# Graph attention on eight cores: reciprocals widened by GpSimd or VectorE and turned by TensorE, in place of a spread by narrow products

## The chip, the cores and the metric

The kernel runs on 8 cores of one Trainium2 chip. Each core has two of the sixteen graphs and a copy of all the weights, and no core talks to another. The metric is the device time of the slowest core in microseconds. Five engines of a core appear below: TensorE (PE, with its weight loads as PEld), VectorE (DVE), ScalarE (ACT), GpSimd (POOL) and SyncE (SP), which issues most DMAs.

## The reference

A layer of masked attention over 512 nodes with 8 heads of 32 columns, ReLU, an output product, a residual and a layer norm without scale or shift:

```python
q, k, v = heads(x @ Wq), heads(x @ Wk), heads(x @ Wv)      # NH = 8, DK = 32
scores = einsum('bhnd,bhmd->bhnm', q, k) / sqrt(32)
scores = where(adj, scores, -inf)
attn = softmax(scores, axis=-1)
out = einsum('bhnm,bhmd->bhnd', attn, v)                   # back to (b, n, 256)
x = layernorm(x + relu(out) @ Wo)                          # x: (16, 512, 256) f32
```

The division by the softmax sum is done late: ReLU of (unnormalised product) times 1/sum is the same, since the sums are positive.

## The kernel before, in words

Everything is written out by hand for each engine, with semaphores between them; the order of the work on an engine is the order in its block of the program. A core does graph b = 0 and then b = 1. For each graph there are 32 steps s: two groups g of four heads, and in a group four tiles t of 128 nodes by four heads h. What a step does:

- TensorE: `scores` (L294) makes 128 nodes x 512 scores in one of three banks of `sc_ps`, three steps ahead (AHEAD = 3); `turn` (L319) turns the probabilities of step s in four 128x128 pieces, by the identity, into a bank of `tr_ps`.
- VectorE: `mask_and_min` (L765) adds the mask and takes the row minimum of the negated scores, into one of 8 slots of `probs`.
- ScalarE: `exp` (L655) turns them into probabilities, and its accumulator leaves the row sums in `den`.
- `copy_turned` takes the turned probabilities from `tr_ps` to `probs_t`, on ScalarE for even steps (L665), on VectorE for odd ones (L780).

Between the steps TensorE has other work at fixed places: products for q, k (L325) and v (L350), `attend` (L372), which multiplies the turned probabilities with v into `av_ps` by products with 32 columns of weights, one head in each 32 partitions, and the output product (L422, and L451 and L456 in the last group).

The work around the change is the reciprocal of the softmax sums. In `av_ps` the partitions are the 32 columns of four heads and the free axis is the 512 nodes; the sums lie the other way, nodes on partitions, one column for each (tile, head). So they must be turned and repeated over 32 partitions. Before: `invert` (L798, VectorE) writes `rden`, 128x16; `spread_rden` (L363, TensorE) runs for each of the 16 columns a product whose weights are that column repeated 32 times and whose moving operand is the identity, so 16 products (32 instructions in the trace) fill a bank of `work_ps`; `copy_rden` (L690, ScalarE) takes it to `rden_t`, and `relu` (L815, VectorE) multiplies with it. GpSimd in `split_relu` (L1012, L1014) parts the result in a high and a low half for the output product.

The last group of graph 1 is cut in three parts (PARTS: tiles 0 and 1, tile 2, tile 3), so that its end can be pipelined: `invert_part` (L807), `spread_part` (L414), `attend_part` (L399), `copy_part_rden` (L695), `relu_part` (L822). Between them VectorE does the residual and statistics of the last tiles (L851, L858, L865, L867, L872), and GpSimd the layer norm of graph 0 (L1037, L1039, four times L1042) and the inverse roots for graph 1 (L1046).

`s_recip` counts the reciprocals, `s_spread` the spreads, `s_rden` the copies, `s_relu` the ReLUs; names with `s_t_` are those of the three parts.

Of the kernel before, what the change touches and what calls it, by code (L numbers as in the profile page):

```python
# [28 lines left out]
P = 128  # L29
# [4 lines left out]
def build(nc, x, x_t, adj, wq, wk, wv, wo, out):  # L34
    B, N, D = x.shape
    NH, DK = 8, D // 8
    NT = N // P
    DT = D // P
    HG = P // DK
    NG = NH // HG  # L40
    GS = NT * HG
# [6 lines left out]
    LAST_G = NG - 1  # L48
# [9 lines left out]
    with ExitStack() as ctx:  # L58
        def sb(name, shape, dt=F32):
            return ctx.enter_context(nc.sbuf_tensor(name, shape, dt))  # L60

        def sem(name):
            return ctx.enter_context(nc.semaphore(name))
# [6 lines left out]
        ident = sb("ident", [P, P])  # L70
# [18 lines left out]
        rden = sb("rden", [P, NG, GS])  # L89
        rden_t = sb("rden_t", [P, NG, N])  # L90
# [18 lines left out]
        work_ps = psum("work_ps", [P, 2, N])  # L109
# [21 lines left out]
        s_copied_v = sem("s_copied_v")  # L131
        s_av = sem("s_av")
        s_recip = sem("s_recip")
        s_spread = sem("s_spread")
        s_rden = sem("s_rden")
        s_relu = sem("s_relu")
# [18 lines left out]
        s_out = sem("s_out")  # L155

        s_t_recip = sem("s_t_recip")
        s_t_spread = sem("s_t_spread")
        s_t_rden = sem("s_t_rden")
        s_t_av = sem("s_t_av")  # L160
# [13 lines left out]
        def cols(t):  # L174
            return slice(t * P, (t + 1) * P)
# [23 lines left out]
        def nodes(p):  # L199

            return slice(PARTS[p][0] * P, PARTS[p][1] * P)
# [84 lines left out]
        def _(pe):  # L286
# [68 lines left out]

            def spread_rden(b, g):

                pe.wait_ge(s_recip, 2 * b + g + 1)
                dst = spread_bank(b, g)
                for t in range(NT):  # L360
                    for h in range(HG):
                        s = t * HG + h
                        last = pe.matmul(dst[h * DK:(h + 1) * DK, cols(t)],  # L363
                                         rden[:, g, s:s + 1].broadcast_to([P, DK]), ident[:],
                                         start=True, stop=True)
                last.then_inc(s_spread, 1)

            def attend(b, g, ms):
# [34 lines left out]

            def spread_part(p):

                pe.wait_ge(s_t_recip, p + 1)
                if p:

                    pe.wait_ge(s_t_rden, p)
                lo, hi = PARTS[p]  # L410
                for t in range(lo, hi):
                    for h in range(HG):
                        s = t * HG + h
                        last = pe.matmul(work_ps[h * DK:(h + 1) * DK, 1, cols(t - lo)],  # L414
                                         rden[:, LAST_G, s:s + 1].broadcast_to([P, DK]), ident[:],
                                         start=True, stop=True)
                last.then_inc(s_t_spread, 1)

            def project_out(t, dst):
# [60 lines left out]
            for b in range(B):  # L480
                first, last = b == 0, b == B - 1
# [166 lines left out]
        def _(act):  # L648
# [34 lines left out]
                         work_ps[:, bank, :]).then_inc(s_vc, 1)  # L683

            def copy_rden(b, g):
                if b:

                    act.wait_ge(s_relu, 2 * b - 1 + g)
                act.wait_ge(s_spread, 2 * b + g + 1)
                act.copy(rden_t[:, g, :], spread_bank(b, g)).then_inc(s_rden, 1)  # L690

# [13 lines left out]
            for b in range(B):  # L705
                first, last = b == 0, b == B - 1
# [46 lines left out]
        def _(dve):  # L753
# [39 lines left out]
            def invert(b, g):  # L793
                if b:

                    dve.wait_ge(s_spread, 2 * b - 1 + g)
                dve.wait_ge(s_exped, STEPS * b + GS * (g + 1))
                dve.reciprocal(rden[:, g, :], den[:, g, :]).then_inc(s_recip, 1)  # L798

            def invert_part(p):  # L800

                lo, hi = PARTS[p]
                if p == 0:
                    dve.wait_ge(s_spread, 2)
                dve.wait_ge(s_exped, STEPS + GS + HG * hi)
                sums = slice(HG * lo, HG * hi)
                dve.reciprocal(rden[:, LAST_G, sums], den[:, LAST_G, sums]).then_inc(s_t_recip, 1)  # L807

            def relu(b, g):
                dve.wait_ge(s_rden, 2 * b + g + 1)  # L810
# [97 lines left out]
            for b in range(B):  # L908
                first, last = b == 0, b == B - 1
# [73 lines left out]
        def _(pool):  # L983
# [8 lines left out]
            def make_mask(t):  # L992
                if t == 0:
                    pool.wait_ge(s_adj1, 16)

                pool.wait_ge(s_masked, GS + HG * (t + 1))
                start_met(pool.tensor_scalar(mask[:, t, :], adj_in[:, t, :], 0.0, NEG_EDGE, ALU.is_equal,  # L997
                                             ALU.mult)).then_inc(s_mask, 1)

            def split_x(c):  # L1000
# [4 lines left out]
                pool.tensor_tensor(xt_lo[:, 1, c, :], xt_in[:, c, :], xt_hi[:, 1, c, :].bitcast(F32),  # L1005
                                   ALU.subtract).then_inc(s_xlo, 1)

            def split_relu(n):

                g = n % NG  # L1010
                pool.wait_ge(s_relu, n + 1)
                start_met(pool.tensor_copy(relu_hi[:, g, :], relu_t[:, g, :])).then_inc(s_rhi, 1)  # L1012
                pool.wait_ge(s_rhi, n + 1)
                pool.tensor_tensor(relu_lo[:, g, :], relu_t[:, g, :], relu_hi[:, g, :].bitcast(F32),  # L1014
                                   ALU.subtract).then_inc(s_rlo, 1)
# [9 lines left out]
            for c in range(DT):  # L1025
                split_x(c)
            split_w("o")
            for t in range(NT):
                make_mask(t)
            split_relu(0)  # L1030
            split_relu(1)

            pool.wait_ge(s_y, 2)
            split_relu(2)
# [42 lines left out]
```

## Time and profile before

| | us |
|---|---|
| median of 2 runs | 108.5 (108.33 to 108.67) |
| the profiled execution, its own time | 109.31 |
| its span on the slowest core (core 4) | 106.9 |
| spans of the eight cores | 104.3 to 106.9 |
| TensorE, VectorE, ScalarE, GpSimd busy in that span | 96.5, 82.8, 74.2, 30.2 |

The span runs from the first to the last instruction of a core; the 2.4 us beside it in the execution's own time lie around the program. Busy times of TensorE are modelled at their ends, so what counts below is the chain of waits and the times at which instructions start. The granted TensorE clock was 0.990 to 0.997 of full speed on all cores.

### The profile page before, as it was taken

How to read it: one execution, taken by the hardware profiler on the slowest of the kernel's cores; microseconds unless marked ns; L12 is line 12 of the kernel's file. 1: busy time of each engine (PE TensorE's matmuls, PEld its weight loads, DVE VectorE, ACT ScalarE, POOL GpSimd, SP SyncE). 2: the span in 40 equal slices, each digit the busy share in tenths (PEclk: the TensorE clock that was granted, in tenths of full speed). 3: DMA queues.
4: the chain of work that ended last, by engine and by line, in shares of the span. 5: the costliest groups of instructions: out<-in, count | busy, mean ns of one | idle time of the engine just before them, and what ended most of it. 6: DMA issues, size and time to landing. Idle time of an engine off the chain costs nothing.

```text
span 106.9 us, 2354 instructions; the slowest of 8 cores (104.3 to 106.9 us)
## 1 busy us (share of the span) xinstructions
PE 96.5 (90%) x803; PEld 69.5 (65%) x803; DVE 82.8 (77%) x221; ACT 74.2 (69%) x182; POOL 30.2 (28%) x35
## 2 busy tenths in 40 slices
PE   5899769999989999999999999999999999999810
PEld 2235428889778888637998663798886638689600
DVE  1135699999899798596999790999999949959461
ACT  4210325999898999964999886799998577684000
POOL 2000460006940000941567000700000003699220
PEclk9999999999999999999999999999999999999998
DMA  2769728898786799950056950000000060000522
GB/s 53 169 184 300 264 53 201 204 199 238 163 199 140 182 339 270 256 136 0 0 117 145 206 126 0 0 9 0 0 0 0 6 198 1 0 6 0 196 98 98
DMA packets 9322, 12.72 MB, mean 119 GB/s; under 512 B 1120, under 2 KB 4704, under 8 KB 9312
## 3 DMA queue, kind: packets, MB, share of 16 engines
q1 hardware_dynamic: 9168, 12.46, 44.4%
q8 instruction: 6, 0.10, 0.4%
q10 hardware_dynamic: 144, 0.13, 0.4%
q14 instruction: 4, 0.03, 0.1%
HBM read 5.24 MB, written 1.05 MB: 59 GB/s over the span
## 4 chain that ended last, share of the span: by engine, by line
PE 65%; DVE 14%; DMA 6%; ACT 5%; issue 5%; SPq 1%; POOLq 1%; POOL 1%; DVEq 1%
PE tr_ps L319 21%; PE sc_ps L294 12%; PE av_ps L372 10%; DMA w_in<-in_L_gnn_Wk 6%; DVE probs L765 5%; PE work_ps L325 5%; PE work_ps L350 5%; DVE probs_t L780 3%; PE work_ps L363 3%; ACT probs L655 3%; PE av_ps L399 2%; DVE mask L771 2%; PE work_ps L422 1%; PE work_ps L336 1%; PE sc_ps L465 1%
## 5 line engine op out<-in xcount | busy, mean ns | idle before, releaser
L655 ACT ACTIVATE probs<-probs,row_min 128x512 f32<-128x512 f32 x64 | 46.1, 723 | 6.5 <-DVE row_min L765 6.4
L765 DVE CUSTOM_DVE_ANT_0 probs<-sc_ps,mask 128x512 f32<-128x512 f32 x63 | 42.3, 686 | 4.6 <-PE sc_ps L294 3.3
L319 PE MATMUL tr_ps<-ident,probs 128*128 128x128 f32 x256 | 38.8, 274 | 2.3 <-DVE probs_t L780 1.2
L319 PEld LDWEIGHTS tr_ps<-ident,probs 128*128 128x128 f32 x256 | 30.9, 140 | 9.4 <-DVE probs_t L780 2.4
L294 PE MATMUL sc_ps<-stacks 96*128 96x512 f32 x60 | 27.4, 457 | 0.0
L665 ACT COPY probs_t<-tr_ps 128x512 f32<-128x512 f32 x33 | 19.0, 578 | 6.4 <-PE tr_ps L319 6.2
L780 DVE COPY probs_t<-tr_ps 128x512 f32<-128x512 f32 x31 | 21.3, 686 | 1.4 <-PE tr_ps L319 1.4
L294 PEld LDWEIGHTS sc_ps<-stacks 96*128 96x128 f32 x60 | 11.3, 189 | 6.0 <-issue 4.8
L997 POOL TENSOR_SCALAR mask<-adj_in 128x512 bf16<-128x512 int32 x4 | 7.7, 1927 | 17.8 <-DMA adj_in<-in_adj 11.9
L655 ACT ACTIVATION_READ_ACCUMULATOR probs<-probs,row_min 128x1 f32 x64 | 12.3, 193 | 0.0
L372 PE MATMUL av_ps<-probs_t,v_sb 128*32 128x512 f32 x96 | 11.5, 596 | 0.0
L1012 POOL CAST xt_hi<-relu_t 128x512 fp32r<-128x512 f32 x3 | 1.8, 610 | 29.5 <-DVE relu_t L815 29.5
L465 PE MATMUL sc_ps<-warm 128*128 128x512 bf16 x13 | 6.0, 617 | 1.2 <-DVE warm L887 1.2
L372 PEld LDWEIGHTS av_ps<-probs_t,v_sb 128*32 128x32 f32 x96 | 2.7, 109 | 4.3 <-issue 4.3
L765 DVE DVE_READ_ACCUMULATOR2_ANT row_min<- 128x1 f32 x64 | 5.3, 82 | 0.0
L350 PE MATMUL work_ps<-w_hi,xt_hi 128*128 128x256 f32 x16 | 5.2, 323 | 0.0
L790 DVE TENSOR_TENSOR qk_parts<-work_ps,qk_parts 128x512 fp32r<-128x512 f32 x6 | 4.1, 684 | 1.3 <-ACT qk_parts L678 1.3
L336 PE MATMUL work_ps<-xt_hi,w_hi 128*128 128x512 f32 x8 | 4.3, 535 | 0.8 <-DVE w_hi L880 0.5
L987 POOL CAST w_hi<-w_in 128x512 fp32r<-128x512 f32 (+1 forms) x3 | 1.6, 536 | 11.6 <-DMA w_in<-in_L_gnn_Wk 10.3
L1042 POOL TENSOR_SCALAR w_in<-v_sb,mean_var,rstd 128x256 f32<-128x256 f32 x4 | 4.8, 1222 | 0.2 <-POOL rstd L1039 0.2
L815 DVE SCALAR_TENSOR_TENSOR relu_t<-av_ps,rden_t 128x512 f32<-128x512 f32 x3 | 2.1, 689 | 3.6 <-PE av_ps L372 3.6
L350 PE MATMUL work_ps<-w_lo,xt_hi 128*128 128x256 f32 x16 | 4.5, 281 | 0.0
(109 smaller groups left out, 129.1 us busy)
## 6 DMA issues: line engine op xcount, KB each, us to landing
stacks<-qk_parts SPq DMA_DIRECT2D x48, 128.0 KB, 2.5
xt_in<-in_x_t SPq DMA_DIRECT2D x4, 256.0 KB, 3.0
adj_in<-in_adj SPq DMA_DIRECT2D x4, 256.0 KB, 8.2
x_res<-in_x SPq DMA_DIRECT2D x2, 512.0 KB, 4.7
adj_in<-in_adj SPq DMA_DIRECT2D x1, 1024.0 KB, 9.1
out<-w_in SPq DMA_DIRECT2D x1, 512.0 KB, 3.4
out<-adj_in SPq DMA_DIRECT2D x3, 128.0 KB, 1.7
w_in<-in_L_gnn_Wq SPq DMA_DIRECT2D x2, 128.0 KB, 5.6
```

The costliest lines, as they stand in the source:

```text
L294: pe.matmul(sc_ps[:, bank(b, s), :], stacks[:, 0, HG * g + h, cols(t)], stacks[:, 1, HG * g + h, :], start=True, stop=True).then_inc(s_sco ...
L319: last = pe.transpose(tr_ps[:, s % 2, cols(m)], probs[:, s % SLOTS, cols(m)], ident[:])
L325: last = pe.matmul(dst, wp[:, which, c, cols(g)], xp[:, b, c, :], start=(c == 0 and n == 0), stop=(c == DT - 1 and n == 2))
L336: pe.matmul(dst, w_hi[:, which, c, cols(g)], xt_hi[:, 0, c, :], start=(c == 0), stop=False)
L350: last = pe.matmul(work_ps[:, bank, i * D:(i + 1) * D], xp[:, b, c, cols(t)], wp[:, 2, c, :], start=(n == 0), stop=(n == 3 * DT - 1))
L372: last = pe.matmul(av_ps[h * DK:(h + 1) * DK, :], v_sb[:, b, m, c0:c0 + DK], probs_t[g][:, h, m, :], start=(m == 0), stop=(m == NT - 1))
L465: pe.matmul(sc_ps[:, 0, :], warm[:, :P], warm[:], start=True, stop=True)
L655: act.activation(probs[:, s % SLOTS, :], probs[:, s % SLOTS, :], ACT.Exp, bias=row_min[:, s:s + 1], scale=-1.0, accum_out=den[:, g, HG * t ...
L665: act.copy(probs_t[g][:, h, :, cols(t)], tr_ps[:, s % 2, :].rearrange("p (m n) -> p m n", m=NT)).then_inc(s_copied_a, 1)
L765: start_met(dve.tensor_tensor_reduce(probs[:, s % SLOTS, :], scored(b, s), mask[:, t, :], 1.0, 3.0e38, ALU.add, ALU.min, row_min[:, s:s + ...
L780: dve.tensor_copy(probs_t[g][:, h, :, cols(t)], tr_ps[:, s % 2, :].rearrange("p (m n) -> p m n", m=NT)).then_inc(s_copied_v, 1)
L997: start_met(pool.tensor_scalar(mask[:, t, :], adj_in[:, t, :], 0.0, NEG_EDGE, ALU.is_equal, ALU.mult)).then_inc(s_mask, 1)
```

## The change

The reciprocals are no longer spread by narrow products. An elementwise copy first widens them on their own partitions: `rden_t` (128 x 512) gets each of the 16 reciprocals 32 times side by side. TensorE then turns `rden_t` in four 128x128 pieces by the identity, as it turns probabilities, into the same bank of `work_ps`; ScalarE copies that back over `rden_t` as before. The new copy is `widen` on GpSimd for three of the four groups, and a `tensor_copy` on VectorE inside `invert_part` for each part of the last group. A new semaphore stands between copy and TensorE (`s_wide`, `s_t_wide`); their declarations are left out here.

```diff
--- before.py
+++ after.py
@@ -355,14 +357,10 @@
 
             def spread_rden(b, g):
 
-                pe.wait_ge(s_recip, 2 * b + g + 1)
+                pe.wait_ge(s_wide, 2 * b + g + 1)
                 dst = spread_bank(b, g)
                 for t in range(NT):
-                    for h in range(HG):
-                        s = t * HG + h
-                        last = pe.matmul(dst[h * DK:(h + 1) * DK, cols(t)],
-                                         rden[:, g, s:s + 1].broadcast_to([P, DK]), ident[:],
-                                         start=True, stop=True)
+                    last = pe.transpose(dst[:, cols(t)], rden_t[:, g, cols(t)], ident[:])
                 last.then_inc(s_spread, 1)
 
             def attend(b, g, ms):
@@ -403,17 +401,13 @@
 
             def spread_part(p):
 
-                pe.wait_ge(s_t_recip, p + 1)
+                pe.wait_ge(s_t_wide, p + 1)
                 if p:
 
                     pe.wait_ge(s_t_rden, p)
                 lo, hi = PARTS[p]
                 for t in range(lo, hi):
-                    for h in range(HG):
-                        s = t * HG + h
-                        last = pe.matmul(work_ps[h * DK:(h + 1) * DK, 1, cols(t - lo)],
-                                         rden[:, LAST_G, s:s + 1].broadcast_to([P, DK]), ident[:],
-                                         start=True, stop=True)
+                    last = pe.transpose(work_ps[:, 1, cols(t - lo)], rden_t[:, LAST_G, cols(t)], ident[:])
                 last.then_inc(s_t_spread, 1)
 
             def project_out(t, dst):
@@ -683,9 +677,6 @@
                          work_ps[:, bank, :]).then_inc(s_vc, 1)
 
             def copy_rden(b, g):
-                if b:
-
-                    act.wait_ge(s_relu, 2 * b - 1 + g)
                 act.wait_ge(s_spread, 2 * b + g + 1)
                 act.copy(rden_t[:, g, :], spread_bank(b, g)).then_inc(s_rden, 1)
 
@@ -793,7 +784,7 @@
             def invert(b, g):
                 if b:
 
-                    dve.wait_ge(s_spread, 2 * b - 1 + g)
+                    dve.wait_ge(s_wide, 2 * b - 1 + g)
                 dve.wait_ge(s_exped, STEPS * b + GS * (g + 1))
                 dve.reciprocal(rden[:, g, :], den[:, g, :]).then_inc(s_recip, 1)
 
@@ -801,10 +792,15 @@
 
                 lo, hi = PARTS[p]
                 if p == 0:
-                    dve.wait_ge(s_spread, 2)
+                    dve.wait_ge(s_wide, 2)
+                    dve.wait_ge(s_relu, 2)
                 dve.wait_ge(s_exped, STEPS + GS + HG * hi)
                 sums = slice(HG * lo, HG * hi)
                 dve.reciprocal(rden[:, LAST_G, sums], den[:, LAST_G, sums]).then_inc(s_t_recip, 1)
+                dve.wait_ge(s_t_recip, p + 1)
+                dve.tensor_copy(rden_t[:, LAST_G, nodes(p)].rearrange("p (s d) -> p s d", d=DK),
+                                rden[:, LAST_G, sums].unsqueeze(2).broadcast_to([P, HG * (hi - lo), DK])
+                                ).then_inc(s_t_wide, 1)
 
             def relu(b, g):
                 dve.wait_ge(s_rden, 2 * b + g + 1)
@@ -1005,6 +1001,14 @@
                 pool.tensor_tensor(xt_lo[:, 1, c, :], xt_in[:, c, :], xt_hi[:, 1, c, :].bitcast(F32),
                                    ALU.subtract).then_inc(s_xlo, 1)
 
+            def widen(b, g):
+
+                if b:
+                    pool.wait_ge(s_relu, 2 * b - 1 + g)
+                pool.wait_ge(s_recip, 2 * b + g + 1)
+                pool.tensor_copy(rden_t[:, g, :].rearrange("p (s d) -> p s d", d=DK),
+                                 rden[:, g, :].unsqueeze(2).broadcast_to([P, GS, DK])).then_inc(s_wide, 1)
+
             def split_relu(n):
 
                 g = n % NG
@@ -1025,10 +1029,14 @@
             for c in range(DT):
                 split_x(c)
             split_w("o")
-            for t in range(NT):
+            widen(0, 0)
+            for t in range(NT - 1):
                 make_mask(t)
             split_relu(0)
+            make_mask(3)
+            widen(0, 1)
             split_relu(1)
+            widen(1, 0)
 
             pool.wait_ge(s_y, 2)
             split_relu(2)
```

**TensorE, graph 1, around step 22.** Before (L294 scores, L319 turn, L363 the spread, L372 attend, L414 and L399 the spread and attend of the first part):

```order
L294 MATMUL sc_ps<-stacks 128x512
L319 MATMUL tr_ps<-ident,probs 128x128 x4
L363 MATMUL work_ps<-ident,rden 32x128 x16
L294 MATMUL sc_ps<-stacks 128x512
L319 MATMUL tr_ps<-ident,probs 128x128 x4
L372 MATMUL av_ps<-probs_t,v_sb 32x512 x12
```

The same rows now:

```order
L296 MATMUL sc_ps<-stacks 128x512
L321 MATMUL tr_ps<-ident,probs 128x128 x4
L363 MATMUL work_ps<-ident,rden_t 128x128 x4
L296 MATMUL sc_ps<-stacks 128x512
L321 MATMUL tr_ps<-ident,probs 128x128 x4
L370 MATMUL av_ps<-probs_t,v_sb 32x512 x12
```

Sixteen narrow products became four wide ones in the same place.

**GpSimd, from the masks of graph 1 to the last split.** Before, with what each waits for:

```order
L997 TENSOR_SCALAR mask<-adj_in 128x512 [waits s_masked,s_adj1,s_const]
L997 TENSOR_SCALAR mask<-adj_in 128x512 [waits s_masked,s_const] x3
L1012 CAST xt_hi<-relu_t 128x512 [waits s_relu,s_const]
L1014 TENSOR_TENSOR xt_lo<-relu_t,xt_hi 128x512 [waits s_rhi]
L1012 CAST xt_hi<-relu_t 128x512 [waits s_relu,s_const]
L1014 TENSOR_TENSOR xt_lo<-relu_t,xt_hi 128x512 [waits s_rhi]
```

The same stretch now:

```order
L1009 COPY rden_t<-rden 128x512 [waits s_recip]
L993 TENSOR_SCALAR mask<-adj_in 128x512 [waits s_masked,s_adj1,s_const]
L993 TENSOR_SCALAR mask<-adj_in 128x512 [waits s_masked,s_const] x2
L1016 CAST xt_hi<-relu_t 128x512 [waits s_relu,s_const]
L1018 TENSOR_TENSOR xt_lo<-relu_t,xt_hi 128x512 [waits s_rhi]
L993 TENSOR_SCALAR mask<-adj_in 128x512 [waits s_masked,s_const]
L1009 COPY rden_t<-rden 128x512 [waits s_recip]
L1016 CAST xt_hi<-relu_t 128x512 [waits s_relu,s_const]
L1018 TENSOR_TENSOR xt_lo<-relu_t,xt_hi 128x512 [waits s_rhi]
L1009 COPY rden_t<-rden 128x512 [waits s_recip,s_relu]
```

Three copies came in, and the fourth mask now stands behind the first split.

**VectorE, behind the last copy of turned probabilities.** Before:

```order
L780 COPY probs_t<-tr_ps 128x4x128 [waits s_turned]
L822 SCALAR_TENSOR_TENSOR relu_t<-av_ps,rden_t 128x128 [waits s_t_av,s_t_rden]
L807 RECIPROCAL rden<-den 128x4 [waits s_exped]
L851 TENSOR_TENSOR adj_in<-sc_ps,x_res 128x256 [waits s_t_y,s_xres]
L858 BN_STATS stats<-adj_in 128x6 [waits s_t_z]
```

Now:

```order
L771 COPY probs_t<-tr_ps 128x4x128 [waits s_turned]
L818 SCALAR_TENSOR_TENSOR relu_t<-av_ps,rden_t 128x128 [waits s_t_av,s_t_rden]
L799 RECIPROCAL rden<-den 128x4 [waits s_exped]
L801 COPY rden_t<-rden 128x128 [waits s_t_recip]
L847 TENSOR_TENSOR adj_in<-sc_ps,x_res 128x256 [waits s_t_y,s_xres]
L854 BN_STATS stats<-adj_in 128x6 [waits s_t_z]
```

The copy of the third part stands between the reciprocal and the residual sums; those of the first two parts stand behind their reciprocals in the same way.

## Rows read from the trace of the kernel before

**Rows 1.** The page: shares of the chain that ended last, by engine.

```profile
PE 65%; DVE 14%; DMA 6%; ACT 5%; issue 5%; SPq 1%; POOLq 1%; POOL 1%; DVEq 1%
```

**Rows 2.** Chain that ended last: start us, us, what (x counts instructions).

```profile
42.92 0.44 PE tr_ps L319 x4
43.36 1.01 PE work_ps L363 x32
44.37 0.86 PE av_ps L372 x8
...
49.67 0.23 PE sc_ps L294
...
58.60 1.00 PE av_ps L372 x8
...
83.13 1.01 PE work_ps L363 x32
84.14 0.43 PE sc_ps L294
...
89.94 0.57 PE work_ps L414 x16
...
93.47 0.43 PE sc_ps L456 x2
...
94.58 0.36 PE work_ps L414 x8
```

**Rows 3.** VectorE timeline: start us, us, what, [idle before <-releaser].

```profile
48.94 0.69 DVE L815 SCALAR_TENSOR_TENSOR relu_t<-av_ps,rden_t 128x512 f32<-128x512 f32 x1 [1.02 <-PE av_ps L372]
...
66.62 0.69 DVE L815 SCALAR_TENSOR_TENSOR relu_t<-av_ps,rden_t 128x512 f32<-128x512 f32 x1 [2.62 <-PE av_ps L372]
...
88.33 0.69 DVE L765 CUSTOM_DVE_ANT_0 probs<-sc_ps,mask 128x512 f32<-128x512 f32 x1 [1.51 <-PE sc_ps L294]
```

**Rows 4.** VectorE timeline, reciprocals of the first and the third group.

```profile
39.84 0.25 DVE L798 RECIPROCAL rden<-den 128x16 f32<-128x16 f32 x1
...
78.81 0.24 DVE L798 RECIPROCAL rden<-den 128x16 f32<-128x16 f32 x1
```

**Rows 5.** Groups by line and form: busy us, mean ns | idle before.

```profile
L997 POOL TENSOR_SCALAR mask<-adj_in 128x512 bf16<-128x512 int32 x4 | 7.7, 1927 | 17.8 <-DMA adj_in<-in_adj 11.9 <-DVE row_min L765 5.8
...
L1012 POOL CAST xt_hi<-relu_t 128x512 fp32r<-128x512 f32 x3 | 1.8, 610 | 29.5 <-DVE relu_t L815 29.5
...
L880 DVE TENSOR_SCALAR w_hi<-w_in 128x256 fp32r<-128x256 f32 x2 | 0.6, 290 | 3.7 <-DMA w_in<-in_L_gnn_Wq 3.7
```

**Rows 6.** VectorE timeline, the last group.

```profile
86.63 0.18 DVE L807 RECIPROCAL rden<-den 128x8 f32<-128x8 f32 x1
...
92.58 0.42 DVE L822 SCALAR_TENSOR_TENSOR relu_t<-av_ps,rden_t 128x256 f32<-128x256 f32 x1
...
96.43 0.69 DVE L780 COPY probs_t<-tr_ps 128x512 f32<-128x512 f32 x1 [1.42 <-PE tr_ps L319]
...
97.24 0.17 DVE L807 RECIPROCAL rden<-den 128x4 f32<-128x4 f32 x1
...
99.49 0.17 DVE L867 TENSOR_SCALAR var_eps<-mean_var 128x2 f32<-128x2 f32 x1
...
101.20 0.41 DVE L872 TENSOR_SCALAR adj_in<-adj_in,mean_var,rstd 128x256 f32<-128x256 f32 x1
```

**Rows 7.** GpSimd timeline, the last group.

```profile
94.09 4.84 POOL L1042 TENSOR_SCALAR w_in<-v_sb,mean_var,rstd 128x256 f32<-128x256 f32 x4 [0.18 <-POOL rstd L1039]
99.75 0.72 POOL L1046 TENSOR_TENSOR rstd<-var_eps,minus_half 128x2 f32<-128x2 f32 x1 [0.81 <-DVE var_eps L867]
```

**Rows 8.** Both timelines near 15 us: a VectorE operation inside one of GpSimd.

```profile
15.04 1.27 POOL L989 TENSOR_TENSOR w_lo<-w_in,w_hi 128x512 fp32r<-128x512 f32 x1
...
15.20 1.39 DVE L771 TENSOR_SCALAR mask<-adj_in 128x512 bf16<-128x512 int32 x1
...
17.12 0.41 DVE L771 TENSOR_SCALAR mask<-adj_in 128x512 bf16<-128x512 int32 x1
```

More of the change, by code:

```diff
@@ L133, in build @@
         s_recip = sem("s_recip")
+        s_wide = sem("s_wide")
         s_spread = sem("s_spread")
@@ L157, in build @@
         s_t_recip = sem("s_t_recip")
+        s_t_wide = sem("s_t_wide")
         s_t_spread = sem("s_t_spread")
```

## The prediction

> **What bounds the kernel now.** I read the chain that ended last first. TensorE holds 65% of it [rows 1]; through most of both graphs it is TensorE piece by piece with hardly a gap. The pieces of interest are those of the spread: each of the three whole ones lasts 1.01 us, the first part 0.57 us, the second 0.36 us [rows 2]; the third part (4 products like the second) I take at 0.36 us too. All of these lie on TensorE's own queue where TensorE is what is waited for. Then I read VectorE's timeline behind each of the three whole spreads, to see whether a lead of TensorE is worth something: there VectorE sits idle 1.02 us and 2.62 us for the product with v, and 1.51 us for scores [rows 3]. So a spread that ends earlier lets VectorE start earlier, as long as the lead is smaller than these gaps. Last come the timelines of VectorE and GpSimd in the last group [rows 6, 7], since VectorE gets new work there.
>
> **TensorE: what is saved.** Four turned pieces of 128x128 take 0.44 us on the chain when they stand among other wide work (L319 at 42.92 [rows 2]). The naive gain for a whole group is 1.01 - 0.44 = 0.57 us. But narrow products (32 columns of weights) and wide ones don't follow one another for nothing. Eight instructions of the product with v take 0.86 us behind the narrow spread (44.37) and 1.00 us behind wide turns (58.60): the first narrow product after wide ones pays 0.14 us. Scores take 0.43 us behind narrow work (84.14) and 0.23 us behind wide (49.67): the return costs 0.20 us [rows 2]. So what the spread leaves behind depends on its neighbours:
> - Groups 1 and 2 (turn, spread, product with v): the spread had paid the entry, and now the product with v pays it. 1.01 - 0.44 - 0.14 = 0.43 us each, 0.86 us.
> - Group 3 (turn, spread, scores; the v product comes later): the spread was a narrow island and now both edges are gone. 1.01 + 0.43 - 0.44 - 0.23 = 0.77 us.
> - Part 1 of the last group, two pieces in place of eight products: 0.57 - 0.22 - 0.14 = 0.21 us. Parts 2 and 3, one piece in place of four: 0.36 - 0.11 - 0.14 = 0.11 us each.
>
> The sum is 0.86 + 0.77 + 0.21 + 0.22 = 2.06 us. Bounds: if no entry had to be paid by the product with v, each of the five that I charged 0.14 gives it back, 0.70 us more, so 2.76 us. Below, a turned piece could cost as much as four narrow products only if these pieces ran slower than those of the probabilities, and nothing in their shape differs; the low end of the range comes from waits.
>
> **Does the lead arrive?** VectorE's gaps are 1.02, 2.62 and 1.51 us against leads of 0.43, 0.43 and 0.77 us in their own groups [rows 3], so each lead passes whole to VectorE. From there the stretch up to the next gap moves as one block: every row in it waits for TensorE, VectorE or ScalarE, and these are all early by the same amount. The GpSimd splits wait for VectorE's ReLU and move too. The DMAs that bring the stacks of graph 1 wait for scores and splits, and so move as well.
>
> **GpSimd: three widening copies.** No row shows GpSimd copying with a repeated element. The nearest are a cast of the same 128x512 at 0.61 us and the mask, an int32 compare and multiply, at 1.93 us [rows 5]; I take 0.7 us, as a copy is nearest to the cast, and keep 1.93 as the other end. The first reciprocal ends at 40.09 (39.84 + 0.25) and TensorE comes to the spread at 43.36: cover 3.3 us. The third ends at 79.05 and is needed at 83.13: cover 4.1 us [rows 2, 4]; the second has more. GpSimd is idle at all three places, except that the first copy now stands ahead of the masks; before the first of these GpSimd sat idle 11.9 us for the adjacency [rows 5], so a copy of 0.7 us inside that idle time delays none of them. The fourth mask moves behind the first split (a cast and a subtraction on a ReLU that started at 48.94 [rows 3]); it comes out a split later at worst and is needed only 12 steps into graph 1. Cost of all this: nothing, at either end of the bound. The new waits (TensorE on the copy instead of on the reciprocal; the next reciprocal on the copy) are all met early.
>
> **VectorE: three copies in the last group.** The nearest row is a one-source operation within SBUF of 128x256 at 0.29 us (L880 [rows 5]). I take 0.29 us for part 1 and 0.20 us for parts 2 and 3, each with 0.03 us for the wait on its own reciprocal.
> - Part 1: behind the reciprocal at 86.63, in the gap of 1.51 us that ends at 88.33. The gap shrinks by 0.77 us to 0.74 us, and 0.32 us fit in. Free.
> - Part 2: ahead of the ReLU at 92.58 [rows 6]. VectorE has no gap from 88.33 to there, so its lead of 0.86 + 0.77 = 1.63 us falls to about 1.4 us. The ReLU ended at 93.0 and now ends at 91.6; TensorE asks for it at L456, at 93.47 before, with a lead of 1.63 + 0.21 = 1.84 us at 91.63. Just met: free, but with nothing left over.
> - Part 3: behind the reciprocal at 97.24. VectorE's copy at 96.43 waited for TensorE, whose lead is then 1.95 us, so that reciprocal moves to 95.29 and ends at 95.46, and the copy wants to start at 95.49. GpSimd at that time does the layer norm of graph 0, four operations of 1.21 us from 94.09 on [rows 7], now from 92.46 on: the third lies at 94.88 to 96.09. Here a row warns. Near 15 us a VectorE mask operation, one source and within SBUF, took 1.39 us instead of 0.41 us; it began while GpSimd was in an operation that ended at 16.31, and itself ended at 16.59 [rows 8]. It was held until GpSimd let go. If the copy is held so, it runs from 96.09 to about 96.29 instead of ending at 95.69. From the end of the old reciprocal (97.41) to the end of the variance at L867 (99.66) VectorE needed 2.25 us, so that now ends at 98.54; GpSimd's root takes 0.09 + 0.72 us more [rows 7], to 99.35. VectorE wants it for L872, at 101.20 before, at 99.14 now (lead 2.06). It waits 0.24 us. If the copy of part 2 has also pushed GpSimd by its 0.2 us, up to 0.45 us. I take 0.3 us. Without a hold the root is there at 98.75 and nothing is lost.
>
> On whether this copy is of the kind that is held, the rows only show that a mask operation and not the PSUM readers beside it were stretched. The Trainium skill (SBUF — State Buffer, "Who interferes with whom") says that a VectorE copy in a two-port mode and any GpSimd operation lock each other out for whole instructions. It adds elsewhere (Vector Engine (DVE) Microarchitecture Reference, 5.1) that a one-source operation that reads one element 32 times did run in that mode, which is this copy's pattern. By that rule the time is the forecast's; without it, the rival's just below.
>
> The gain is 2.06 - 0.3 = 1.76 us: the profiled execution's 109.31 us would be 107.55, and its span 105.1. The median of the two runs, 108.5, lies 0.8 us under that execution; the change is the same in both, so I predict **106.75 us**, 1.6% less. This case's own range is 106.3 to 107.1.
>
> **Rivals.**
> - *No hold.* The third copy runs beside GpSimd. Gain 2.06 us, 106.45. For it: the reciprocal at 97.24 ran beside the layer norm in 0.17 us [rows 6, 7]; against it: rows 8.
> - *The edges cost nothing.* The 0.14 us belong to something else than narrow behind wide, so 2.76 us come out, less 0.3: 106.05. Against it stand the two equal products of rows 2.
> - *The lead of groups 1 and 2 is used up.* Between the gaps VectorE and ScalarE are almost full, and a hidden limit (a probability slot, the third bank of scores) could hold the middle of the kernel where it was. Then 0.86 us go: gain 0.9, 107.6. Against it: each gap is larger than its lead, and after 66.62 VectorE starts on TensorE's word.
> - *Two holds.* GpSimd's four operations follow one another without a gap, and the copy may not get in between the third and the fourth. It ends at 97.5, the variance at 99.75, the root at 100.56 against a need at 99.14: 1.45 us lost, gain 0.6, 107.9.
> - *Slower: GpSimd's widening is slow.* If reading one element over and over throws GpSimd off its pace, TensorE waits at each spread. The waits are (w - 3.3) and (w - 4.1) for a copy of w us; they eat the gain at w = 4.6, and at w = 5.5, with the second group also late, the time is 110.6. Against it: its longest operation of this size is 1.93 us [rows 5].
>
> **How the numbers follow.** Forecast 0.47, no hold 0.18, edges free 0.12, lead used up 0.12, two holds 0.07, slow GpSimd 0.04. 2% is 2.17 us, about what a measurement of this kernel can tell from no change; the bound is 106.33. Below it lie the edges-free case, half of the no-hold case and a fifth of the forecast's, for its spread: 0.12 + 0.09 + 0.09 = 0.30. Slower by over 2% is the last rival alone, 0.04; the rest, 0.66, is within 2%. The range takes in all but the outer tenths: from 106.0 (edges free) to 107.8 (lead used up, with its spread).
>
> **What the profile of the changed kernel would show.** The turned pieces of the spread at 0.44 us a group; the product with v behind them at 1.00 us for eight instructions; scores behind the third at 0.23 us. GpSimd's widening under 2 us, and TensorE not waiting for it. VectorE's gaps before the two ReLUs shortened by some 0.4 us, the one before 88 us by 0.8 us and filled by a copy of 0.3 us. The third copy stretched to some 0.8 us inside the layer norm, and a short wait of L868 (L872 before) for GpSimd. The forecast is wrong if TensorE waits at a spread, if VectorE's gaps vanish, or if the second or third copy is stretched well past 1 us.

## The result and the profile after

The changed kernel takes 0.985 of the time before (95% interval 0.981 to 0.990): at 108.4 us that is 1.6 us less (1.1 to 2.1). The forecast was 1.76 us. The total lies near it, but three terms are not as forecast, and they cancel in part: a hold that cost 0.3 us in the forecast didn't happen; a later end of the last output transfer, of which the prediction says nothing, takes back 1.0 us of the span; and the time beside the span, which the prediction kept as it was, fell by 0.4 us.

The page after, engines and the chain's shares:

```profile
PE 92.5 (88%) x691; PEld 66.9 (64%) x691; DVE 82.4 (78%) x224; ACT 74.6 (71%) x182; POOL 32.3 (31%) x38
...
PE 66%; DVE 12%; DMA 9%; issue 5%; SPq 2%; ACT 1%; POOLq 1%; POOL 1%; DVEq 0%
```

112 TensorE instructions are gone, and three were added on VectorE and on GpSimd. The chain that ended last, core 7 (start us, us, what; L321 is the turn, L370 the product with v, L296 the scores, L410 and L397 spread and product with v of the parts):

```profile
42.40 0.44 PE work_ps L363 x4
42.84 0.99 PE av_ps L370 x8
43.83 0.43 PE sc_ps L296
...
81.30 0.44 PE work_ps L363 x4
81.73 0.23 PE sc_ps L296
...
87.33 0.22 PE work_ps L410 x2
87.55 1.86 PE av_ps L397 x32
...
90.64 0.56 PE sc_ps L450 x2
...
91.87 0.11 PE work_ps L410
91.98 1.01 PE av_ps L397 x32
```

Set beside [rows 2]: the spread is down from 1.01 to 0.44 us, the product with v behind it up from 0.86 to 0.99 us, scores behind the third spread down from 0.43 to 0.23 us. To compare the two executions I take times from the first spread on, since what lies before it waits for the first loads and differs from core to core by some us. Scores behind the first group's product: 43.83 - 42.40 = 1.43 us after, 1.01 + 0.86 = 1.87 us before [rows 2]: 0.44 us won. The same for VectorE's waits, with the rows that answer to [rows 3]:

```profile
47.55 0.69 DVE L811 SCALAR_TENSOR_TENSOR relu_t<-av_ps,rden_t 128x512 f32<-128x512 f32 x1 [0.57 <-PE av_ps L370]
...
64.78 0.69 DVE L811 SCALAR_TENSOR_TENSOR relu_t<-av_ps,rden_t 128x512 f32<-128x512 f32 x1 [2.18 <-PE av_ps L370]
...
84.65 0.18 DVE L799 RECIPROCAL rden<-den 128x8 f32<-128x8 f32 x1
84.87 0.29 DVE L801 COPY rden_t<-rden 128x256 f32<-128x256 f32 x1
85.72 0.69 DVE L756 CUSTOM_DVE_ANT_0 probs<-sc_ps,mask 128x512 f32<-128x512 f32 x1 [0.55 <-PE sc_ps L296]
```

The gaps shrank from 1.02, 2.62 and 1.51 us to 0.57, 2.18 and 0.55 us, and the last one took in the first widening copy. Counted from the first spread, the second ReLU comes 66.62 - 43.36 - (64.78 - 42.40) = 0.88 us earlier, the scores at 88.33 come 1.65 us earlier. GpSimd's widening copies:

```profile
L1009 POOL COPY rden_t<-rden 128x512 f32<-128x512 f32 x3 | 1.8, 611 | 20.8 <-DVE rden L789 20.8
```

0.61 us each, as the cast; no TensorE instruction waits for one. The end of the last group, VectorE's timeline, with two rows of GpSimd's: the third of its layer norm operations and its inverse root:

```profile
89.88 0.23 DVE L801 COPY rden_t<-rden 128x128 f32<-128x128 f32 x1
...
90.02 0.42 DVE L818 SCALAR_TENSOR_TENSOR relu_t<-av_ps,rden_t 128x256 f32<-128x256 f32 x1
...
93.93 1.22 POOL L1050 TENSOR_SCALAR w_in<-v_sb,mean_var,rstd 128x256 f32<-128x256 f32 x1
...
94.62 0.23 DVE L801 COPY rden_t<-rden 128x128 f32<-128x128 f32 x1
...
96.94 0.17 DVE L863 TENSOR_SCALAR var_eps<-mean_var 128x2 f32<-128x2 f32 x1
...
97.19 0.72 POOL L1054 TENSOR_TENSOR rstd<-var_eps,minus_half 128x2 f32<-128x2 f32 x1 [0.84 <-DVE var_eps L863]
...
98.28 0.40 DVE L868 TENSOR_SCALAR adj_in<-adj_in,mean_var,rstd 128x256 f32<-128x256 f32 x1
...
101.43 0.40 DVE L868 TENSOR_SCALAR adj_in<-adj_in,mean_var,rstd 128x256 f32<-128x256 f32 x1
```

The third copy (94.62) starts 0.69 us into a GpSimd operation and is done 0.30 us before that ends. It takes 0.23 us like the second one (89.88), which meets none of these long operations, and GpSimd's takes 1.22 us as before; so neither is stretched, and the same holds on all eight cores. The last VectorE instruction starts 59.03 us after the first spread. In the kernel before, core 4, it is this one:

```profile
104.35 0.40 DVE L872 TENSOR_SCALAR adj_in<-adj_in,mean_var,rstd 128x256 f32<-128x256 f32 x1
```

That is 104.35 - 43.36 = 60.99 us after the first spread: **1.96 us won** by then. But the end of the span moves less. SyncE's wait for the last output transfer (in total, times, longest), in the kernel before (core 4) and in the changed one:

```profile
SPq L58 <- DMA out<-adj_in: 1.8, 1, 1.8
```

```profile
SPq L58 <- DMA out<-adj_in: 2.7, 1, 2.7
```

From the end of the last VectorE instruction to the end of the span it is 2.15 to 2.24 us on the eight cores before and 3.05 to 3.37 us after. The queues that moved something from 104.3 us to the end (packets, MB, share), kernel before, core 4:

```profile
q1 hardware_dynamic: 144, 0.13, 15.2%
q10 hardware_dynamic: 144, 0.13, 15.1%
```

And from 101.4 us to the end in the changed kernel, core 7:

```profile
q10 hardware_dynamic: 144, 0.13, 10.9%
q1 hardware_dynamic: 144, 0.13, 10.7%
q14 instruction: 1, 0.01, 0.8%
```

Beside the two output transfers (q1 from SyncE, q10 from ScalarE) a packet of program text (kind instruction) is fetched on q14. On the eight cores it starts 1.3 to 1.6 us behind the end of the last VectorE instruction. In the kernel before the nearest two start 3.2 to 3.6 and 3.8 us behind it, and so a microsecond or more behind the end of the span. That became the question for the experiments.

The time of an execution is longer than its longest span, and this rest changed too. It is 2.33 to 2.45 us in all 51 executions of the kernel before that stood beside the experiments, and 1.89 to 2.15 us in the twelve of the changed one: on average 0.4 us less. So the balance from the first spread on is 1.96 - 1.0 + 0.4 = 1.4 us, and the measured 1.6 us (1.1 to 2.1) agrees with it.

### The profile page after: what moved, and what is told of

Its sections match the earlier page's. It is cut to its first block, busy times and chain, and to the rows that moved or that the text cites. A ratio compares the mean times of both kernels' runs of the same rounds, so it can differ in the third digit from the quotient of the medians.

```text
span 105.0 us, 2136 instructions; the slowest of 8 cores (103.0 to 105.0 us)
## 1 busy us (share of the span) xinstructions
PE 92.5 (88%) x691; PEld 66.9 (64%) x691; DVE 82.4 (78%) x224; ACT 74.6 (71%) x182; POOL 32.3 (31%) x38
## 4 chain that ended last, share of the span: by engine, by line
PE 66%; DVE 12%; DMA 9%; issue 5%; SPq 2%; ACT 1%; POOLq 1%; POOL 1%; DVEq 0%
PE tr_ps L321 23%; PE sc_ps L296 13%; PE av_ps L370 11%; PE work_ps L352 5%; PE work_ps L327 5%; DVE probs L756 5%; DMA w_in<-in_L_gnn_Wk 4%; DMA stacks<-qk_parts 4%; DVE probs_t L771 3%; PE av_ps L397 3%; PE work_ps L416 1%; SPq L248 1%; PE work_ps L363 1%; PE work_ps L338 1%; DVE adj_in L847 1%
## 5 line engine op out<-in xcount | busy, mean ns | idle before, releaser
L321 PE MATMUL tr_ps<-ident,probs 128*128 128x128 f32 x256 | 38.7, 274 | 2.2 <-DVE probs_t L771 1.2
L321 PEld LDWEIGHTS tr_ps<-ident,probs 128*128 128x128 f32 x256 | 30.9, 140 | 8.9 <-DVE probs_t L771 2.4
L296 PE MATMUL sc_ps<-stacks 96*128 96x512 f32 x60 | 27.4, 457 | 1.4 <-DMA stacks<-qk_parts 1.4
L296 PEld LDWEIGHTS sc_ps<-stacks 96*128 96x128 f32 x60 | 11.3, 189 | 7.6 <-issue 6.4
L370 PE MATMUL av_ps<-probs_t,v_sb 128*32 128x512 f32 x96 | 11.5, 598 | 0.0
L1009 POOL COPY rden_t<-rden 128x512 f32<-128x512 f32 x3 | 1.8, 611 | 20.8 <-DVE rden L789 20.8
L459 PE MATMUL sc_ps<-warm 128*128 128x512 bf16 x13 | 4.7, 510 | 1.2 <-DVE warm L883 1.2
L370 PEld LDWEIGHTS av_ps<-probs_t,v_sb 128*32 128x32 f32 x96 | 2.5, 109 | 4.6 <-issue 4.6
L352 PE MATMUL work_ps<-w_hi,xt_lo 128*128 128x256 f32 x16 | 4.5, 280 | 0.0
```

Of the source, the lines that this page charges most:

```text
L296: pe.matmul(sc_ps[:, bank(b, s), :], stacks[:, 0, HG * g + h, cols(t)], stacks[:, 1, HG * g + h, :], start=True, stop=True).then_inc(s_sco ...
L321: last = pe.transpose(tr_ps[:, s % 2, cols(m)], probs[:, s % SLOTS, cols(m)], ident[:])
L352: last = pe.matmul(work_ps[:, bank, i * D:(i + 1) * D], xp[:, b, c, cols(t)], wp[:, 2, c, :], start=(n == 0), stop=(n == 3 * DT - 1))
L370: last = pe.matmul(av_ps[h * DK:(h + 1) * DK, :], v_sb[:, b, m, c0:c0 + DK], probs_t[g][:, h, m, :], start=(m == 0), stop=(m == NT - 1))
L459: pe.matmul(sc_ps[:, 0, :], warm[:, :P], warm[:], start=True, stop=True)
```

## The experiments

"Mid" is the time from the first spread's start in TensorE's timeline to the end of the last VectorE instruction; "tail" is from there to the end of the span. Between the eight cores of a run mids differ by at most 0.2 us and tails by at most 0.6 us, so they show tenths where whole times don't. (The timeline has the wide spread's start about 0.1 us earlier against the chain than the narrow one's, so mids of kernels with wide spreads read that much too long.) "Rest" is an execution's time less its longest span. Kernel before: mid 61.44, tail 2.2, rest 2.4. Changed kernel: 59.6, 3.2, 1.95.

**1. The changed kernel again.**

> The changed kernel once more, for its profile. In its first profile the last output transfer, issued on ScalarE's queue, lands 2.7 us after issue against 1.8 us before, on all eight cores, which takes back 1.0 of the 1.96 us won up to the last VectorE instruction. Theory X, the late landing belongs to this kernel: the tail behind the last VectorE instruction is again 3.0 to 3.4 us on all cores. Rival Y, it was that execution's: the tail is 2.2 us again. The time under either theory: 0.98 to 0.99 of before.

Mid 59.6 and tail 3.1 to 3.3 on all eight cores; time 0.983 of before (0.976 to 0.990). Theory X stands: the late landing belongs to the kernel.

**2. The three whole groups only.**

```diff
             def spread_part(p):
-                pe.wait_ge(s_t_wide, p + 1)
+                pe.wait_ge(s_t_recip, p + 1)
...
-                    last = pe.transpose(work_ps[:, 1, cols(t - lo)], rden_t[:, LAST_G, cols(t)], ident[:])
+                    for h in range(HG):
+                        s = t * HG + h
+                        last = pe.matmul(work_ps[h * DK:(h + 1) * DK, 1, cols(t - lo)],
+                                         rden[:, LAST_G, s:s + 1].broadcast_to([P, DK]), ident[:],
+                                         start=True, stop=True)
             def invert_part(p):
-                dve.wait_ge(s_t_recip, p + 1)
-                dve.tensor_copy(rden_t[:, LAST_G, nodes(p)] ...).then_inc(s_t_wide, 1)
```

> Only the three whole groups are widened by GpSimd and turned; the three parts of the last group are spread by narrow products as before. Theory of the edges (narrow work behind wide costs 0.14 us, wide behind narrow 0.20 us): 0.43 + 0.43 + 0.77 = 1.63 us less TensorE time from the first spread to the end. Rival, no edges: 3 x 0.57 = 1.71 us, spread evenly, 0.57 in each group. The two totals are close; the chain's own pieces decide: the product with v behind the spread at 1.00 us (edges) or 0.86 us (none), and scores behind the third spread at 0.23 us (edges) or 0.43 us (none). Time about 106.9 us, or 0.9 us less than that if the tail is short.

Time 0.980 (0.973 to 0.986), mid 59.9, tail 2.1 to 2.6, rest 2.3. So 1.53 us, or 1.6 with the offset above, come from the groups. The chain around the third spread, core 4:

```profile
78.84 0.44 PE work_ps L363 x4
79.27 0.24 PE sc_ps L296
79.51 0.44 PE tr_ps L321 x4
79.95 2.71 PE av_ps L370 x24
```

Scores behind the wide spread cost 0.24 us, as the edges have it. And this kernel, with the short tail, is no slower than the whole change.

**3. The last group only.** The mirror image: `spread_rden`, `invert` and `copy_rden` as before, no `widen`; the parts as in the changed kernel.

> Only the three parts of the last group are widened by VectorE and turned; the whole groups are spread by narrow products as before. Forecast by the edges: 0.21 + 0.11 + 0.11 = 0.43 us, less the 0.1 us that TensorE waits for the first part's ReLU behind the added copy, so 0.3 us gained from the first spread to the last VectorE instruction. Rival, no edges: 0.35 + 0.25 + 0.25 = 0.85 us gained. If VectorE's copies bind instead, nothing or a loss up to 0.4 us. Time 0.995 to 1.00 of before.

Time 1.001 (0.996 to 1.006), mid 61.1 to 61.3, tail 3.0 to 3.3. The parts win 0.1 to 0.3 us, as the edges have it and not the 0.85 us of the rival, and the tail of 3.2 us comes in with them, as does the short rest (2.0 us). In sum the last group's change wins nothing.

**4. The edges without the change.**

```diff
-                        if s == 22:
-
-                            pe.wait_ge(s_z, 1)
-                            spread_rden(1, 0)
...
+                        if s == 23:
+
+                            pe.wait_ge(s_z, 1)
+                            spread_rden(1, 0)
                         if s == 23:
                             attend(1, 0, (1,))
```

> The kernel before with one move: the narrow spread of graph 1's first group goes one step later on TensorE, from a place between turn and scores to directly ahead of the product with v, which is narrow too. No work is taken away. Theory of the edges: one narrow island less, so 0.14 + 0.20 = 0.34 us gained up to the last VectorE instruction. Rival, no edges: 0.00 us, or a loss of some tenths if ScalarE's copy of the reciprocals, 0.7 us later, holds up exponentials.

Mid 61.5, time 1.003 (0.998 to 1.007): nothing won. The chain, core 4:

```profile
80.35 0.61 DVE probs_t L780
...
81.01 0.66 PE tr_ps L319 x4
81.67 1.01 PE work_ps L363 x32
82.68 2.58 PE av_ps L372 x24
85.26 0.43 PE sc_ps L294
```

The entry edge is there: 24 instructions of the product with v take 2.58 us behind the narrow spread, 2.71 us behind wide turns. But TensorE, rid of 1.2 us ahead of the turn (the spread's 1.01 us and 0.20 us at the scores), came to it too early and waited for VectorE's copy (80.35 to 80.96, then a turn of 0.66 us in place of 0.44). So the spread in its old place had covered VectorE's work. The changed kernel, with 0.67 us of spread and scores there, shows no such wait on its chain.

**5 and 6. Whose program text is fetched.** Six tiny VectorE instructions in the kernel before, sixteen in the changed one, at the start where VectorE idles 3.7 us for the first weights:

```diff
             dve.memset(warm[:], 0.0).then_inc(s_warm, 1)
+            for i in range(6):
+                dve.memset(pad[:, i:i + 1], 0.0)
```

> The kernel before with six tiny VectorE memsets of one column added at its very start, where VectorE idles 3.7 us for the first weights; nothing else changes. The late last transfer (2.7 us instead of 1.8) came with the three added VectorE copies, in the changed kernel and with the last group's change alone, and with them one transfer of the queue of kind instruction now lies inside that last output transfer. Theory Z: the number of VectorE's instructions sets when its next piece of program is fetched, and six more put that fetch into the last transfer: the tail behind the last VectorE instruction becomes 3.1 us in place of 2.2 us, and the time 1.0 us longer (109 us beside 108). Rival: the tail belongs to what the last group does (the copies' data or the order of its semaphores): tail 2.2 us, time as before.

> The changed kernel with sixteen tiny VectorE memsets of one column added at its start, in the same idle time. Theory Z: the fetch comes sixteen instructions earlier, ahead of the last output transfer: tail 2.2 us, time 0.9 us less than the changed kernel's, about 105.6 us or 0.975 of before. Rival: the tail stays at 3.1 us and the time at 0.983 to 0.985 of before.

Six in the kernel before: mid 61.7, tail 2.1 to 2.3, time 0.999 (0.994 to 1.005). The expectation failed, but the packet had moved: on core 4 it lies between 100 and 104.2 us, and the last transfer is issued at 104.29; on all cores it starts 0.9 to 1.0 us ahead of the end of the last VectorE instruction. Six instructions were too many and carried it past. Why the mid is 0.2 us longer is open. Sixteen in the changed kernel: mid 59.6, **tail 2.1 to 2.2 us on all eight cores**, time 0.981 (0.978 to 0.985). As theory Z had it, the tail is the short one again. The time is 0.4 us below the changed kernel's, give or take 0.6 us, where 0.9 us were expected. From 101 us to the end of the longest core only the outputs move:

```profile
q1 hardware_dynamic: 144, 0.13, 13.9%
q10 hardware_dynamic: 144, 0.13, 13.9%
...
out<-adj_in ACTq DMA_DIRECT2D x1, 128.0 KB, 1.7
```

**7. Plain copies on GpSimd.**

```diff
-            for t in range(NT):
-                start_met(pool.tensor_scalar(out_sb[:, t, :], z[:, t, :], mean_var[0][:, t, 0:1], ...
+            for t in range(7):
+                two = slice(t % 2 * 2, t % 2 * 2 + 2)
+                if t:
+                    pool.wait_ge(s_norm, t)
+                pool.tensor_copy(out_sb[:, two, :], z[:, two, :]).then_inc(s_norm, 1)
```

> The changed kernel with GpSimd's four layer norm operations of graph 0 (1.22 us each, two operands by partition) replaced by seven plain copies of 128x512, 0.61 us each, over about the same time. It leaves out the layer norm of graph 0. In the changed kernel VectorE's third widening copy ran in 0.23 us in the middle of such an operation, unheld, while a mask operation of VectorE was held by a GpSimd subtraction and by a cast. Theory P: it depends on GpSimd's operation, and plain copies hold VectorE's copy: the copy behind the third reciprocal takes 0.3 to 0.8 us on most cores. Rival Q: VectorE's widening copy is never held, whatever GpSimd does: 0.23 us on all cores.

The third copy took 0.23 us on all eight cores. That looks like rival Q, but decides little: on core 4 the GpSimd copy beside it runs from 91.40 to 92.01 us and VectorE's starts at 91.92, so a hold would have been 0.1 us at most, and all cores have the same phase.

**8. A slow GpSimd.**

```diff
+                for n in range(6):
+                    pool.tensor_copy(rden_t[:, g, :] ..., rden[:, g, :] ...).then_inc(s_again, 1)
+                    pool.wait_ge(s_again, 6 * (2 * b + g) + n + 1)
                 pool.tensor_copy(rden_t[:, g, :] ..., rden[:, g, :] ...).then_inc(s_wide, 1)
```

> The changed kernel with each of GpSimd's three widening copies made seven times over, each waiting for the one before: about 4.8 us in place of 0.61 us. It measures the cover. From the trace of the changed kernel, reciprocal to spread: 3.3 us in group 1, 5.2 us in group 2, 4.1 us in group 3. Theory of the cover: TensorE waits 1.5 us in group 1, nothing in group 2 and 0.7 us in group 3, and the time is 2.2 us above the changed kernel's, near 108.9. Rival: other slack (VectorE's gaps behind each spread, 0.6, 2.2 and 0.6 us) takes up part of it, and under 1.5 us show.

Time 1.012 (1.006 to 1.018), about 2.9 us over the changed kernel's 0.985. Core 4, who waited for whom (us in total, times, longest), and the end of the third group's copies in the chain:

```profile
PE work_ps L365 <- POOL rden_t L1015: 2.5, 2, 1.6
```

```profile
80.38 0.62 POOL rden_t L1012
...
81.05 0.62 POOL rden_t L1015
81.67 0.14 issue
81.81 0.63 PE work_ps L365 x4
```

TensorE waited twice, 1.6 and 0.9 us (expected 1.5 and 0.7), and twice the spread took 0.63 us in place of 0.44, as a turn does behind a wait. That is 2.9 us, and the time shows as much (2.9 us, give or take 0.8), so the rival, with under 1.5 us, is out. The cover is 3.1 us in group 1 (4.7 us of copies less 1.6).

**9. Three instructions.** The edit of experiment 5 with three memsets, as many as the change adds to VectorE.

> The kernel before with three tiny VectorE memsets at its start, as many instructions as the change adds to VectorE. Six of them moved the fetch of program from 1.7 us behind the start of the last packets to 2.0 us ahead of it and so past the last transfer, whose tail stayed at 2.2 us. Theory Z (VectorE's instruction count sets the fetch): three land it inside the last transfer, as the change does: one transfer of kind instruction in that stretch, tail 3.1 us on all cores, time up to 1.0 us (0.9%) longer. Rival: tail 2.2 us and time as before, and the change's tail has another cause.

Mid 61.4 as before, tail 3.0 to 3.6 us on all cores, time 1.006 (1.001 to 1.010). Core 4, from 103 us to the end:

```profile
q10 hardware_dynamic: 144, 0.13, 9.2%
q1 hardware_dynamic: 144, 0.13, 9.2%
q14 instruction: 1, 0.01, 0.5%
...
out<-adj_in ACTq DMA_DIRECT2D x1, 128.0 KB, 2.7
```

Theory Z is shown: nothing but the number of VectorE's instructions differs, the packet is back in the last transfer, and on core 4 that lands at 2.7 us after issue in place of 1.8. In every kernel with 224 VectorE instructions (the changed one and experiments 3, 7, 8 and 9) the packet starts 1.3 to 1.7 us behind the end of the last one, and the tail is 3.0 to 3.6 us on all cores; in every other it lies elsewhere, and the tail is at most 2.7 us. By what a packet of 8 KB holds up a transfer of 128 KB for so long is not shown.

The spans are 0.9 us longer or more, the timed runs only 0.6 us (0.1 to 1.1). The rest explains it: 1.98 to 2.07 us in the twelve executions here, against 2.34 to 2.45 us in the seventeen of the kernel before beside them. The same three instructions that lengthen the tail take nearly 0.4 us off behind the span. Kernels with 221 VectorE instructions (the one before, experiments 2 and 4) have a rest of 2.3 to 2.5 us; those with more have one of 1.8 to 2.2 us, but for 3 of 70 executions at 2.3 to 2.5. That the fetch behind the end of the span makes the rest longer would fit, but is not shown.

**10. Subtractions on GpSimd.** As experiment 7, with four `tensor_tensor` subtractions, and `dve.tensor_copy(pad[:], ident[:])` behind the third widening copy.

> The changed kernel with GpSimd's four layer norm operations replaced by four subtractions of 128x512 with both operands in SBUF (1.28 us each, the kind that held VectorE's mask near 15 us), and a plain VectorE copy of 128x128, identity to a spare tile, behind the third widening copy. It leaves out the layer norm of graph 0. Both VectorE copies fall into the middle of the third subtraction (2.70 to 3.98 us after the first starts; the widening copy starts at 3.1). Theory P (GpSimd's kind of operation decides): the widening copy is held for up to 0.9 us. Rival Q (it is never held): 0.23 us; then the plain copy behind it tells whether repeating an element is what frees it (plain copy held, 0.5 us or more) or not (plain copy free as well, about 0.2 us).

Again 0.23 us, and 0.22 us for the plain copy, and again the phase spoils it: a subtraction of a tile from itself took 1.04 us, not 1.28, so the third ended at 92.76 us on core 0 and the copies started at 92.70 and 92.84. Where the plain copy met the start of the fourth, it was GpSimd's operation that took longer, 1.12 us. What was measured cleanly is the row of the changed kernel alone: beside its layer norm operation a VectorE copy isn't held. Why the mask of [rows 8] was held and this copy not is open.

This kernel has one VectorE instruction more than the changed one, four more than before, and its tail is 2.2 to 2.6 us: one is enough to move the packet out, to 0.5 to 0.9 us ahead of the end of the last VectorE instruction.

**11 and 12. Sixteen memsets and one island less, beside the changed kernel.**

```diff
-                        if s == 22:
+                        if s == 23:
 
                             copied(0, GS)
                             pe.wait_ge(s_qklo, 3)
                             attend(0, 0, (0,))
```

> The changed kernel with the sixteen memsets of the run before (tail 2.2 us) and, new, the first quarter of graph 0's first product with v moved on TensorE from directly behind the spread to directly ahead of the other three quarters, so that one narrow island goes. Theory of the edges: 0.14 + 0.20 = 0.34 us less from spread to the last VectorE instruction, 59.3 us. Rival, as when the spread was moved in the kernel before: TensorE then comes to the next turn too early and waits for VectorE's copy, so under 0.1 us. Time 0.975 to 0.98 of before.

> The changed kernel beside the one with both additions, on the same chip: ratio 0.983 to 0.985 of before; if the fetch costs in an unprofiled run what it costs in the trace, 0.9 us more than the one with both, apart from the latter's 0.3 us.

With both: mid 59.6, the same as without the move, tail 2.1 to 2.7, time 0.990 (0.978 to 1.001), too wide to tell from 0.98. The move wins nothing, as its rival said (core 4):

```profile
42.38 0.61 DVE probs_t L772
43.00 0.04 issue
43.04 0.66 PE tr_ps L322 x4
43.70 3.57 PE av_ps L371 x32
```

The product in one piece takes 3.57 us, against 0.99 + 2.71 us, but TensorE first waits for VectorE's copy. For the changed kernel beside it there is no ratio, so what its expectation says of the time stays open; its profile gives mid 59.6 and tail 3.0 to 3.3 us once more.

## Why the prediction was right, and where not

- **TensorE's savings**, 2.06 us by the edges: 1.96 us in the trace. This is the mechanism of the change, and it was right. The groups gave 0.44, 0.44 and 0.77 us against 0.43, 0.43 and 0.77; the chain's rows and the two halves (experiments 2 and 3) agree, and the naive 0.57 us per group is refuted by the product with v at 0.99 us.
- **Does the lead arrive**: yes, each gap of VectorE shrank by the lead. "Lead used up" is out.
- **GpSimd's copies**: 0.61 us, forecast 0.7, free. The cover of 3.3 us measured 3.1 us in experiment 8; the slow rival's mechanism is real and its price was right, its condition (seven times the work) isn't met.
- **Part 2, "just met, but with nothing left over"**: the margin was negative. L450 took 0.56 us in the chain, against 0.43 us for L456 before, so TensorE waited 0.13 us for the ReLU behind the second copy. That is about what lacks between 2.06 and 1.96.
- **Part 3, the hold**: this step failed. The forecast was 0.3 us for a copy held until GpSimd lets go; it ran in 0.23 us in the middle of GpSimd's operation, and the root was there 0.4 us before it was wanted (97.91 against 98.28). The rival "no hold" has the mechanism. The rule of the Trainium skill (SBUF — State Buffer, "Who interferes with whom"), that a two-port VectorE copy and a GpSimd operation lock each other out, differs here from the measurement, and the measurement decides. That the copy ran in such a mode is an inference from its pace: 0.23 us for 128 columns and 0.29 us for 256 add 0.5 ns a column, while the ReLU's 0.42 us for 256 and 0.69 us for 512 add 1.1 ns a column. So it ran at a fast pace and was still not held. Experiments 7 and 10 could not say on what it depends.
- **What the prediction lacks**: it added up the work of five engines, took the 2.4 us beside the span as the same in both kernels, and left the program text out. Three more VectorE instructions moved a fetch into the last output transfer, which cost 0.9 to 1.0 us of the span, and shortened the rest by 0.4 us. The net cost is the 0.6 us (0.1 to 1.1) of experiment 9. The forecast of 1.76 us meets the measured 1.6 in part by luck: the hold was counted and absent, this net cost present and uncounted, and both are losses. The kernel with the packet moved away (0.981, that is 2.0 us less, 1.7 to 2.4) doesn't single out the first rival's 2.06 us, since its gain holds the shorter rest as well.

## What to carry to other kernels

Cost narrow and wide TensorE products by their neighbours as well as by themselves: read the same product behind both kinds in the trace, and count the islands that an edit makes or removes. Removing work gains only where the next engine's wait was for it, which its gap behind the place shows; work in front of a turn may be the cover of another engine's copy (experiments 4 and 11). And when a change moves instruction counts, look at what transfers of program text stand in the last microseconds: a handful of idle instructions can move one, for better or worse. The whole change is 0.3 us faster than experiment 2 up to the last VectorE instruction and has a tail 1.0 us longer. And compare whole times beside the spans, since what lies outside them can change too.

## What the runs showed that was not expected

A piece of program is fetched by a transfer of its own (q14, 0.01 MB), whose moment depends on how many VectorE instructions went before. With the kernel before's 221 it lay behind the end of the span, with 3 more inside the last transfer. With 4 or 6 more it lay up to 1.0 us ahead of the end of the last VectorE instruction, with 19 more about 4 us ahead, and the tail was short again. Inside, it goes with a landing of that transfer of 128 KB at 2.6 to 2.9 us after issue in place of 1.8 us, on eight of eight cores of the changed kernel. The same three instructions shorten what an execution takes beside its longest span from 2.4 to 2.0 us.
